# Layer-0 attention: the side work of a step placed anew, and ScalarE's first ring eviction of a half moved ahead of the second pair's exponentials

## The chip, the cores and the metric

The kernel runs on one core of one Trainium2 chip. The metric is the device time of one execution, in microseconds. The engines are TensorE (PE; its weight loads are listed apart as PEld), VectorE (DVE), ScalarE (ACT), GpSimd (POOL) and SyncE (SP), which here only issues DMAs. Each runs its own instruction stream in order and waits on semaphores.

## What is computed

Two layers on x of 16 x 256 x 128 (batch, rows, width), each `x = x + s * silu(g)`, with s an attention and g a mixture of experts, both on the layer-normalised x. The change touches layer 0's attention, 16 heads of 64 with two null keys per head:

```python
xn = (x - mu) * rsqrt(var + eps) * gamma
q, k, v = heads(xn @ w_q), heads(xn @ w_k), heads(xn @ w_v)
k, v = concat([nk, k]), concat([nv, v])          # two null keys and values
q = q / |q| * q_scale ;  k = k / |k| * k_scale
sim = q k^T * 8 + alibi, causal
out = softmax(sim) v                              # per head
return concat_heads(out) @ w_out
```

Then follow layer 0's experts (top 1 of 8), layer 1's attention (one head of 128) and layer 1's experts (top 2 of 8). The arithmetic is float32.

## The kernel before

Layer 0's attention runs as 16 steps, one per batch b (`step` on each engine). Steps 0 to 5 come first, then layer 0's experts, then steps 6 to 15, into which layer 1's norms, gate and routing are woven (steps 7 and later; `RANK_STEP` are the steps 10, 12 and 14). A step has eight pairs of heads c = 0 to 7, in four halves d of two pairs each. In step b the attention of batch b runs, and beside it side work for other batches, in the same queues:

- The ring. Two PSUM banks take turns for the projections of x (`("unit", u, 2)`, batch b+2: units 0 to 3 and 4 to 7 are the queries and keys of the two halves of the rows, 8 to 11 the values, for batch b+1 or b+2 by their third number) and the transposes of normalised queries and keys of batch b+1 (`("qk", i, 1)`). `RING_USES` says for each half d which uses stand in its parts 0, 1 and 2. TensorE fills a bank (L1345 units, L1364 qk), ScalarE evicts it (L1738, L1751, L1753), in the same order.
- GpSimd squares each evicted unit of batch b+2 (L1128, two buffers, so square i waits for the sums of square i-2), VectorE sums each square (`sums`, L1932), and after the eighth makes the seeds of the inverse roots (`seeds`, L1939 to L1945). At the start of its next step GpSimd does Newton's rounds (L1138, 12 small operations) and multiplies queries and keys by the roots (L1143, eight products); each product lets one `qk` transposition go.
- The shares of batch b-1. VectorE computes the reciprocal sums and the null keys' shares (`denominators`, L2050 to L2058), TensorE transposes them (`turn_comb`, L1412), VectorE evicts them (`comb_out`, L2065). SP then writes the reciprocals to DRAM (L1036) and, when that has landed, reads them back broadcast, twice 512 KB (L1039; `spread`). GpSimd multiplies the heads' outputs by them (`scale_out`, L1167, four products). TensorE projects the scaled outputs (`project`, L1419 and L1422, four halves), VectorE evicts (`yT_out`), and in the step after, TensorE turns the result back (`turn_back`, L1430) and VectorE stores it (`y_back`, L2081).

GpSimd's order in a step is: Newton and the eight products of batch b+1; squares 0 and 1 of batch b+2; a small root for layer 1 (from step 7); `scale_out` of batch b-1; then for i = 2 to 7 square i and, in steps 1 to 4 and 11 to 15, one or two scatters of rows (`DMA_INDIRECT`, L653); at i = 6 and 7, from step 6, parts of a residual. Steps 14 and 15 have no squares.

The attention itself: `scores` of a pair (L1374) into the pair's two banks, `rows_max` on VectorE (L2032), four exponentials in two `probs` on ScalarE (L1762), `turn_p` back on TensorE (L1387) into the same banks, `turned` on VectorE (L2041), `weigh` on TensorE (L1399). Scores of pair c+2 wait for `turned(c)`, since they write its banks. TensorE's order in a half is: ring part 0, `turn_p` of the first pair and what `behind_turns` puts there, ring part 1, `turn_p` of the second pair and `behind_turns`, ring part 2, scores of the next two pairs, `weigh` of these two.

## Time and profile before

| | |
|---|---|
| median of 3 runs | 1071.03 us (1065.3 to 1072.23) |
| the profiled execution's own time | 1065.73 us |
| its span | 1063.9 us |
| mean granted TensorE clock | 0.978 |
| busy: TensorE, its weight loads | 956.1 us (90%), 705.6 us (66%) |
| busy: VectorE, ScalarE, GpSimd | 706.5 (66%), 634.2 (60%), 649.6 us (61%) |

Steps 0 to 5 lie at about 75 to 315 us, layer 0's experts at 315 to 403, steps 6 to 15 at 403 to 815, layer 1 behind. In the rows below, "L" with a number is a line of the kernel, "arena" is the large SBUF buffer that holds most tiles, "bank" a PSUM bank; what stands in square brackets at the end of a row is how long the engine stood idle ahead of it and what ended that.

### The profile page before, as it was taken

Reading aid. Unit: us, or ns where it says so; the run is one execution under the profiler, and the core shown is the slowest. Engines: PE = TensorE matmul, PEld = TensorE weight load, DVE = VectorE, ACT = ScalarE, POOL = GpSimd, SP = SyncE. Lnnn points to the kernel's source line nnn. Section 1 sums busy time; section 2 is a strip of 40 time slices with the busy share of each in tenths; the row PEclk is TensorE's granted clock in tenths of the full one; section 3 lists DMA queues with packets and bytes.
Section 4 is the critical chain, followed back from the end, with each engine's and each line's share of the span. In section 5 each row is a group of like instructions: output and inputs, shape, how many; then the busy total and the mean of one; then the engine's idle time right before and its main releaser. Section 6 shows DMA issues by size and latency. Waiting matters only on the chain.

```text
span 1063.9 us, 21196 instructions
## 1 busy us (share of the span) xinstructions
PE 956.1 (90%) x6330; PEld 705.6 (66%) x6330; DVE 706.5 (66%) x2589; ACT 634.2 (60%) x1945; POOL 649.6 (61%) x803
## 2 busy tenths in 40 slices
PE   5698799999989988999999999899888999999965
PEld 2475566566658876666655665566556888899964
DVE  6988776886773334868778778687876473445634
ACT  4467766766754457677676766657665455344432
POOL 4663777788755543676676568788745651455540
PEclk9889999999998999999999999999999999999998
DMA  9300202202326783032030230212223034778758
GB/s 295 72 6 6 41 26 64 70 26 63 85 98 179 215 232 87 6 74 59 27 64 8 62 69 26 67 39 66 56 57 75 31 86 133 227 230 233 213 171 237
DMA packets 95442, 103.17 MB, mean 97 GB/s; under 512 B 10095, under 2 KB 83030, under 8 KB 95088
## 3 DMA queue, kind: packets, MB, share of 16 engines
q1 hardware_dynamic: 88752, 89.36, 32.7%
q0 software_dynamic: 6592, 12.65, 3.4%
q8 instruction: 44, 0.72, 0.3%
q14 instruction: 54, 0.44, 0.2%
HBM read 77.54 MB, written 23.50 MB: 95 GB/s over the span
## 4 chain that ended last, share of the span: by engine, by line
PE 52%; DVE 16%; ACT 11%; issue 8%; DMA 5%; POOL 4%; SPq 3%; DVEq 0%; POOLq 0%; ACTq 0%
PE bank L1345 11%; ACT arena L1762 7%; PE bank L821 7%; PE bank L832 6%; PE bank L1374 6%; PE bank L1422 5%; PE bank L1387 4%; PE bank L1399 4%; DVE arena L2032 3%; PE bank L1364 2%; DMA arena<-in_b 2%; DVE arena L2041 2%; ACT arena L1738 2%; DVE arena L2058 2%; DVE arena L1932 1%
## 5 line engine op out<-in xcount | busy, mean ns | idle before, releaser
L1762 ACT ACTIVATE arena<-arena 128x128 f32<-128x128 f32 (+1 forms) x512 | 225.8, 443 | 114.9 <-DVE arena L2032 114.9
L1128 POOL TENSOR_TENSOR arena<-arena 128x512 f32<-128x512 f32 x128 | 133.5, 1048 | 142.7 <-ACT arena L1738 103.9
L2032 DVE CUSTOM_DVE_ANT_0 arena<-bank,arena 128x128 f32<-128x128 f32 (+1 forms) x512 | 178.5, 415 | 61.4 <-PE bank L1374 61.0
L1345 PE MATMUL bank<-arena 128*128 128x512 f32 x384 | 207.8, 634 | 6.2 <-ACT arena L1738 4.6
L1738 ACT ACTIVATE arena<-bank 128x512 f32<-128x512 f32 x192 | 112.8, 588 | 61.0 <-PE bank L1345 60.8
L2041 DVE COPY arena<-bank 128x384 f32<-128x384 f32 x256 | 131.0, 549 | 20.6 <-PE bank L1387 20.2
L1387 PEld LDWEIGHTS bank<-const,arena 128*128 128x128 f32 x768 | 89.7, 142 | 63.0 <-issue 35.1
L1143 POOL TENSOR_TENSOR arena<-arena 128x512 f32<-128x512 f32 x128 | 129.6, 1049 | 1.3
L782 POOL DMA_INDIRECT expert_out<-arena x71 | 71.3, 1004 | 91.1 <-DVE arena L921 42.4
L1387 PE MATMUL bank<-const,arena 128*128 128x128 f32 x768 | 114.1, 279 | 12.3 <-ACT arena L1762 12.0
L1932 DVE TENSOR_REDUCE arena<-arena 128x8 f32<-128x512 f32 x128 | 85.6, 680 | 54.1 <-POOL arena L1128 53.7
L1364 PEld LDWEIGHTS bank<-const,arena 128*128 128x128 f32 x512 | 61.2, 147 | 76.4 <-issue 39.2
L867 ACT ACTIVATE arena<-bank,arena 128x256 f32<-128x256 f32 (+1 forms) x160 | 58.8, 450 | 85.5 <-PE bank L821 85.5
L653 POOL DMA_INDIRECT expert_rows<-XN,slots x92 | 91.8, 998 | 27.3 <-issue 20.0
L1374 PE MATMUL bank<-arena 64*128 64x128 f32 (+1 forms) x1024 | 103.0, 340 | 1.2 <-DVE arena L2041 1.2
L1364 PE MATMUL bank<-const,arena 128*128 128x128 f32 x512 | 83.2, 288 | 20.9 <-POOL arena L1143 20.6
L1399 PE MATMUL bank<-arena 128*64 128x256 f32 (+1 forms) x1024 | 97.3, 332 | 0.0
L1762 ACT ACTIVATION_READ_ACCUMULATOR arena<-arena 128x1 f32 x512 | 96.2, 188 | 0.0
L1167 POOL TENSOR_TENSOR arena<-arena 128x512 f32<-128x512 f32 x64 | 79.6, 1274 | 17.5 <-DMA arena<-recip_rows 17.5
L1374 PEld LDWEIGHTS bank<-arena 64*128 64x128 f32 x1024 | 72.7, 188 | 26.1 <-issue 17.0
L1399 PEld LDWEIGHTS bank<-arena 128*64 128x64 f32 x1024 | 63.5, 137 | 39.6 <-issue 20.9
L1345 PEld LDWEIGHTS bank<-arena 128*128 128x128 f32 x384 | 63.5, 196 | 36.4 <-issue 18.2
(304 smaller groups left out, 1663.3 us busy)
## 6 DMA issues: line engine op xcount, KB each, us to landing
arena<-in_wp SPq DMA_DIRECT2D x40, 514.0 KB
arena<-recip_rows SPq DMA_DIRECT2D x30, 512.0 KB, 6.6
XN<-in_wp SPq DMA_DIRECT2D x24, 514.0 KB
arena<-expert_rows SPq DMA_DIRECT2D x46, 129.0 KB
arena<-in_b SPq DMA_DIRECT2D x64, 64.0 KB
arena<-expert_out SPq DMA_DIRECT2D x16, 256.0 KB, 5.3
expert_out<-fill SPq DMA_DIRECT2D x11, 338.6 KB, 7.6
expert_rows<-fill SPq DMA_DIRECT2D x1, 2644.5 KB, 21.1
```

Source lines behind the costliest of these rows:

```text
L1128: pool.tensor_tensor(sq[:, i % 2], r, r, ALU.mult).then_inc(S["sq_done"], 1)
L1143: pool.tensor_tensor(raw[:, t, 512 * k:512 * k + 512].rearrange("p (h d) -> p h d", d=DH), raw[:, t, 512 * k:512 * k + 512].rearrange("p ( ...
L1345: mm = pe.matmul(RING[bnk][:, :], xa[:, p, t * P:(t + 1) * P], wqkv[:, 512 * k:512 * k + 512], start=True, stop=True)
L1364: mm = pe.transpose(RING[bnk][:, P * c:P * c + P], raw[:, t, 512 * k + P * c:512 * k + P * c + P], ident)
L1374: mm = pe.matmul(PAIRBANK[c % 2][k][:, P * t:P * t + n], qT[r:r + 64, p, c, t * P:(t + 1) * P], kT[r:r + 64, p, c, 0:n], start=True, stop= ...
L1387: mm = pe.transpose(PAIRBANK[c % 2][k][:, P * j:P * j + P], SPb[:, c % 2, 384 * k + P * j:384 * k + P * j + P], ident)
L1399: mm = pe.matmul(OB[64 * k:64 * k + 64, N * (c % 2) + P * j:N * (c % 2) + N], Vt[:, p, j, DH * h:DH * h + DH], PTb[:, c % 2, 384 * k + N * ...
L1738: ins = act.activation(dst, src[:, :], ACT.Copy)
L1762: ins = act.activation(w, w, ACT.Exp, bias=nm[:, p, 16 * t + h:16 * t + h + 1], scale=-1.0, accum_out=den[:, p, 16 * t + h:16 * t + h + 1])
L1932: v.tensor_reduce(ss[:, t, 8 * k:8 * k + 8], sq[:, i % 2].rearrange("p (h d) -> p h d", d=DH), AX.X, ALU.add).then_inc(S["ss_done"], 1)
L2032: ins = v.tensor_tensor_reduce(out=SPb[:, c % 2, 384 * k + P * t:384 * k + P * t + n], in0=PAIRBANK[c % 2][k][:, P * t:P * t + n], in1=ali ...
L2041: v.tensor_copy(PTb[:, c % 2, 384 * k:384 * k + 384], PAIRBANK[c % 2][k][:, 0:384]).then_inc(S["pt_evac"], 1)
```

## The change

- `RING_USES`: unit 3 and qk 6 move from part 2 of d = 1 to parts 0 and 1 of d = 2; unit 4 from part 0 to part 1; qk 7 and unit 5 from part 1 to part 2, which then has four uses.
- The shares: `denominators` is cut into `root_sums` (behind `turned(0)`) and `shares` (behind `turned(1)`); `turn_comb` and `comb_out` move from pair 1 to pair 2.
- `turn_back` moves from behind ring part 2 of d = 0 to behind `turn_p` of pair 0, and no longer waits for `comb_evac`; `y_back` moves to behind `turned(0)`.
- The four halves of `project` move from pairs 4 to 7 (5 to 7 in steps 0, 10, 12 and 14) to pairs 6 and 7, two each. `null_at` is 5 instead of 4 in steps 10, 12 and 14.
- `ranks1` moves to behind `turn_p` and `behind_turns` of the second pair.
- ScalarE: ring part 0 is evicted behind the first pair's two `probs`, ahead of the second pair's first.
- VectorE: `norm_rows` moves ahead of `turned(0)`; sums 0 to 7 stood at pairs 2, 3, 4, 4, 5, 6, 6, 7, ahead of `turned`; now they stand at 2, 4, 4, 5, then 4 and 5 behind `turned(5)`, and 6 and 7 at pair 6 ahead of `turned(6)`, with `seeds` behind them, which stood behind `turned(7)`.

GpSimd's and SP's programs are not touched.

```diff
--- before.py
+++ after.py
@@ -79,8 +79,8 @@
 
 RING_USES = {
     0: ([("unit", 8, 1)], [("unit", 10, 1), ("qk", 0, 1)], [("qk", 1, 1), ("unit", 0, 2), ("qk", 2, 1)]),
-    1: ([("qk", 3, 1)], [("unit", 1, 2), ("qk", 4, 1)], [("unit", 2, 2), ("qk", 5, 1), ("unit", 3, 2), ("qk", 6, 1)]),
-    2: ([("unit", 4, 2)], [("qk", 7, 1), ("unit", 5, 2)], [("unit", 6, 2), ("unit", 7, 2)]),
+    1: ([("qk", 3, 1)], [("unit", 1, 2), ("qk", 4, 1)], [("unit", 2, 2), ("qk", 5, 1)]),
+    2: ([("unit", 3, 2)], [("qk", 6, 1), ("unit", 4, 2)], [("qk", 7, 1), ("unit", 5, 2), ("unit", 6, 2), ("unit", 7, 2)]),
     3: ([("unit", 9, 1)], [("unit", 11, 1)], [])}
 NFOUR = NPAIR // 2
 
@@ -324,7 +324,7 @@
 
         def null_at(b):
 
-            return 4 if isinstance(b, int) and (b == 0 or b in RANK_STEP) else 3
+            return 4 if isinstance(b, int) and b == 0 else 5 if isinstance(b, int) and b in RANK_STEP else 3
 
         def ring_use(b, use):
 
@@ -1425,7 +1425,6 @@
 
             def turn_back(b, p):
                 pe.wait_ge(S["yT_evac"], b + 1)
-                pe.wait_ge(S["comb_evac"], b + 2)
                 for t in range(2):
                     mm = pe.transpose(MISC[:, N + t * D:N + (t + 1) * D], OT[p][:, 0, t * P:(t + 1) * P], ident)
                 mm.then_inc(S["y_turned"], 1)
@@ -1453,10 +1452,10 @@
                             pe.wait_ge(S[f"xa_in{p}"], (i + 1) * 16)
                         ring_in(use, ring_bank(b, use), b, (p + use[2]) % 2)
 
-                first = null_at(b) + 1 if before else NPAIR
-
                 def behind_turns(c):
-                    if c == 1 and before and not flushed:
+                    if c == 0 and before and not (isinstance(b, int) and b < 2):
+                        turn_back(b - 2, p)
+                    if c == 2 and before and not flushed:
                         turn_comb(b - 1)
                     if isinstance(b, int) and b == 0 and c == 3:
 
@@ -1471,28 +1470,24 @@
                         if isinstance(b, int) and b == 0:
                             pe.wait_ge(S["rank_evac"], 1)
                         null_scores(1 - p)
-                    if c >= first:
-                        if c == first and more:
-                            pe.wait_ge(S["sn_step"], b * 3 + 4)
-                        project(b - 1, 1 - p, c - first)
-                        if c == NPAIR - 1 and first > 4:
-                            project(b - 1, 1 - p, 3)
+                    if c == NPAIR - 2 and before and more:
+                        pe.wait_ge(S["sn_step"], b * 3 + 4)
+                    if c >= NPAIR - 2 and before:
+                        for half in (2 * c - 2 * NPAIR + 4, 2 * c - 2 * NPAIR + 5):
+                            project(b - 1, 1 - p, half)
 
                 for d in range(NFOUR):
                     ring(d, 0)
                     turn_p(b, 2 * d)
                     behind_turns(2 * d)
                     ring(d, 1)
+                    turn_p(b, 2 * d + 1)
+                    behind_turns(2 * d + 1)
                     if g is not None and d == 1:
                         pe.wait_ge(S["comb_evac"], b)
                         pe.wait_ge(S["y_evac"], b - 1)
                         ranks1(g, MISC)
-                    turn_p(b, 2 * d + 1)
-                    behind_turns(2 * d + 1)
                     ring(d, 2)
-                    if d == 0 and before and not (isinstance(b, int) and b < 2):
-                        turn_back(b - 2, p)
-
                     if d + 1 < NFOUR:
                         for c in (2 * d + 2, 2 * d + 3):
                             pe.wait_ge(S["pt_evac"], b * 16 + (2 * c - 2))
@@ -1783,8 +1778,8 @@
                     c = 2 * d
                     probs(b, p, c, 0)
                     probs(b, p, c, 1)
+                    ring(d, 0)
                     probs(b, p, c + 1, 0)
-                    ring(d, 0)
                     probs(b, p, c + 1, 1)
                     if d:
                         out_evac(b, p, d - 1)
@@ -2046,6 +2041,10 @@
                                 nsn[:, p].rearrange("p (h n) -> p h n", n=2), ALU.subtract).then_inc(S["nsub_done"], 1)
 
             def denominators(b, p):
+                root_sums(b, p)
+                shares(b)
+
+            def root_sums(b, p):
                 v.wait_ge(S["pn_done"], b + 1)
                 v.tensor_reduce(dsum, pn.rearrange("p (h n) -> p h n", n=2), AX.X, ALU.add).then_inc(S["den_step"], 1)
                 v.wait_ge(S["den_step"], b * 2 + 1)
@@ -2053,6 +2052,8 @@
                 v.tensor_tensor(dsum, dsum, den[:, p], ALU.add).then_inc(S["den_step"], 1)
                 v.wait_ge(S["den_step"], b * 2 + 2)
                 v.reciprocal(comb[:, :, 2 * H:3 * H], dsum.rearrange("p (t h) -> p t h", t=2)).then_inc(S["rd1_done"], 1)
+
+            def shares(b):
                 v.wait_ge(S["rd1_done"], b + 1)
                 for t in range(2):
                     ins = v.tensor_tensor(comb[:, t, 0:2 * H].rearrange("p (h n) -> p h n", n=2),
@@ -2104,9 +2105,13 @@
                         tables(v, link, 0, (c - 2,))
                     if c == NPAIR - 2:
                         null_sub(b, p)
+                    if x1 and c == 0:
+                        norm_rows(x1 - 1)
                     if more == 2:
                         for i in SUMS.get(c, ()):
                             sums(b + 2, i)
+                    if c == 6 and more == 2:
+                        seeds(b + 2)
                     if routing and c == 0:
                         first_logits()
                     turned(b, c)
@@ -2124,20 +2129,23 @@
                             blocks(v, link, 0, CNT0[:, 0:8], T // BLK, (c - 1,))
                         if c in (3, 4):
                             rows(v, link, c - 1)
+                    if c == 0 and before and not (isinstance(b, int) and b < 2):
+                        y_back(b - 2)
                     if c == 0 and before and not flushed:
-                        denominators(b - 1, 1 - p)
+                        root_sums(b - 1, 1 - p)
                     if c == 1 and before and not flushed:
+                        shares(b - 1)
+                    if c == 2 and before and not flushed:
                         comb_out(b - 1)
                     if c == 3 and isinstance(b, int) and b in RANK_STEP:
                         tile_ranks(v, link, RANK_STEP[b], MISC)
                     if c == null_at(b) and more:
                         null_scores(b + 1, 1 - p)
-                    if c == 7 and more == 2:
-                        seeds(b + 2)
+                    if c == 5 and more == 2:
+                        sums(b + 2, 4)
+                        sums(b + 2, 5)
                     if isinstance(b, int) and c == 2 and b in (FB + 3, FB + 8):
                         make_mask(v, link, 8 if b == FB + 3 else 4)
-                    if x1 and c == 0:
-                        norm_rows(x1 - 1)
                     if x1 and c == 5 and b in RANK_STEP:
                         positions(v, link, RANK_STEP[b])
                     if isinstance(b, int) and b == FB + 1 and c == 5:
@@ -2152,8 +2160,6 @@
                 for d in range(NFOUR):
                     pair(2 * d)
                     pair(2 * d + 1)
-                    if d == 0 and before and not (isinstance(b, int) and b < 2):
-                        y_back(b - 2)
                     if d == NFOUR - 1 and before:
                         yT_out(b - 1, 1 - p)
 
@@ -2164,7 +2170,7 @@
                         rows_max(b + 1, 1 - p, 0)
                         rows_max(b + 1, 1 - p, 1)
 
-            SUMS = {2: (0,), 3: (1,), 4: (2, 3), 5: (4,), 6: (5, 6), 7: (7,)}
+            SUMS = {2: (0,), 4: (1, 2), 5: (3,), 6: (6, 7)}
             sums(1, 0)
             second_norm(v, 16, 4, 2)
             sums(1, 1)
```

## Rows read from the trace of the kernel before

**Rows 1.** Windows: busy time by engine, then clock, DMA share, GB/s; attention stages

```profile
75.00:315.00 240.00, 223.03 (x1468) 144.92 (x1466) 182.07 (x640) 166.38 (x533) 166.91 (x205) 0.98 0.21 53
...
403.00:815.00 412.00, 378.84 (x2598) 252.42 (x2597) 309.46 (x1127) 279.21 (x914) 280.41 (x361) 1.00 0.22 50
```

**Rows 2.** Waits of TensorE, whole span: waiter, releaser, total us, times, longest

```profile
PE bank L1364 <- POOL arena L1143: 20.6, 13, 7.0
PE bank L1412 <- DVE arena L2058: 12.3, 13, 2.2
...
PE bank L1374 <- DVE arena L2041: 1.2, 2, 0.8
```

**Rows 3.** Timeline of TensorE, batch 3: start, duration, operation, idle before

```profile
197.57 0.65 PE L1364 MATMUL bank<-const,arena 128*128 128x128 f32 x4 [1.04 <-POOL arena L1143]
...
205.78 0.94 PE L1387 MATMUL bank<-const,arena 128*128 128x128 f32 x6
```

**Rows 4.** Timeline of GpSimd, batch 3

```profile
204.48 1.04 POOL L1128 TENSOR_TENSOR arena<-arena 128x512 f32<-128x512 f32 x1
...
210.77 4.96 POOL L1167 TENSOR_TENSOR arena<-arena 128x512 f32<-128x512 f32 x4 [0.35 <-DMA arena<-recip_rows]
...
228.49 1.03 POOL L1128 TENSOR_TENSOR arena<-arena 128x512 f32<-128x512 f32 x1 [0.31 <-DVE arena L1932]
...
232.34 4.62 POOL L1138 TENSOR_TENSOR arena<-arena 128x64 f32<-128x64 f32 x12 [0.36 <-DVE arena L1945]
```

**Rows 5.** Timeline of VectorE, batch 3

```profile
200.42 0.40 DVE L2065 COPY arena<-bank 48x256 f32<-48x256 f32 x1
...
206.67 0.69 DVE L1932 TENSOR_REDUCE arena<-arena 128x8 f32<-128x512 f32 x1
207.28 1.01 DVE L2041 COPY arena<-bank 128x384 f32<-128x384 f32 x2
```

**Rows 6.** The reciprocals: timeline of SP and GpSimd (batches 3, 15), landing of reads

```profile
200.85 0.32 SPq L1036 DMA_DIRECT2D recip_rows<-arena  x1
202.28 1.30 SPq L1039 DMA_DIRECT2D arena<-recip_rows  x2
...
790.78 0.33 SPq L1036 DMA_DIRECT2D recip_rows<-arena  x1
...
800.28 4.97 POOL L1167 TENSOR_TENSOR arena<-arena 128x512 f32<-128x512 f32 x4 [9.07 <-DMA arena<-recip_rows]
...
arena<-recip_rows SPq DMA_DIRECT2D x30, 512.0 KB, 6.6
```

**Rows 7.** Timelines of TensorE and GpSimd, batches 2 and 13

```profile
155.64 0.66 PE L1364 MATMUL bank<-const,arena 128*128 128x128 f32 x4 [0.94 <-POOL arena L1143]
...
169.84 4.96 POOL L1167 TENSOR_TENSOR arena<-arena 128x512 f32<-128x512 f32 x4
...
711.01 0.63 PE L1364 MATMUL bank<-const,arena 128*128 128x128 f32 x4 [1.55 <-POOL arena L1143]
...
724.83 4.95 POOL L1167 TENSOR_TENSOR arena<-arena 128x512 f32<-128x512 f32 x4
```

**Rows 8.** Timelines of TensorE and ScalarE, batch 8

```profile
491.52 0.63 PE L1364 MATMUL bank<-const,arena 128*128 128x128 f32 x4 [0.96 <-POOL arena L1143]
...
493.57 0.38 PE L1412 MATMUL bank<-const,arena 128*48 128x128 f32 x2 [0.76 <-DVE arena L2058]
...
505.58 1.12 PE L1345 MATMUL bank<-arena 128*128 128x512 f32 x2 [0.25 <-ACT arena L1738]
...
516.64 1.63 ACT L424 ACTIVATE XN<-RA,small 128x128 f32<-128x128 f32 x4
...
519.28 1.58 PE L1374 MATMUL bank<-arena 64*128 64x128 f32 x16
```

**Rows 9.** Windows around the start of batch 12, columns as in rows 1

```profile
660.00:664.00 4.00, 2.27 (x9) 0.89 (x8) 3.93 (x16) 4.00 (x18) 3.37 (x9) 1.00 0.01 2
664.00:672.00 8.00, 6.94 (x42) 5.00 (x42) 5.62 (x16) 3.80 (x8) 8.00 (x9) 0.79 0.09 29
```

## The prediction

> **What bounds the kernel now.** The change lives in the sixteen attention steps of layer 0, so I began with the stage windows. In 75–315 us (steps 0 to 5) TensorE is busy 223 of 240 us, in 403–815 us (steps 6 to 15) 379 of 412, at a clock of 0.98 and 1.00 [rows 1]: the stream of matmuls sets the pace, and all that a reordering can win there is the 50 us that TensorE stands idle. The table of waits says for what: 20.6 us for GpSimd's normalising product (L1143), 12.3 us for the shares on VectorE (L2058) [rows 2]. Both recur once per step (13 times each). So I took one step, batch 3, and followed who makes TensorE wait. The transposes qk 0 start at 197.57 after 1.04 us of waiting for GpSimd [rows 3]. GpSimd is a chain without air from the scaling by the reciprocals (`scale_out`, L1167) at 210.77 through the squares, the scatters and Newton's steps at 232.34 to the next product; all that stands in it is 0.31 us for sums and 0.36 us for the seeds. And that chain begins with a wait of 0.35 us for the DMA of the reciprocals [rows 4]. The loop of such a step is therefore: qk 0, `comb_out`, the DMA, `scale_out`, squares, seeds, Newton, next qk 0. In batch 3 the DMA is on it with no slack at all.
>
> **The part that costs: `comb_out` one pair later.** Before, `comb_out` runs at 200.42 to 200.82, 3.25 us after qk 0 [rows 3, 5]. Now `turn_comb` stands behind the transposes of pair 2, and VectorE takes it after `sums(0)` and `turned(2)`. `sums(0)` needs square 0, which ends at 204.48 + 1.04 = 205.52, 7.95 after qk 0 [rows 4]; then 0.6 for the sums (206.67 to 207.28), 0.95 for `turned(2)` and 0.4 for `comb_out` [rows 5]: 9.9 after qk 0. TensorE is there in time: without the wait for the shares the transposes of pair 2 (0.94 us at 205.78, [rows 3]) end some 7.4 after qk 0. So SP issues the reciprocals 6.6 us later.
>
> How long they then take: where GpSimd waits for them, issue and end of the wait are known. Batch 15 gives 790.78 to 800.28 (9.5 us), batch 3 200.85 to 210.77 (9.9) [rows 4, 6]. The median landing of one of the two reads, 6.6 us after an issue at 202.28, would make 8.0 [rows 6]. I take 9.5 and keep 8.0 and 9.9 for the range. The data are then there at 9.9 + 9.5 = 19.4 us after qk 0; before, `scale_out` began at 13.2. Nothing else covers this: in GpSimd's order squares 2 to 7, the scatters and the next normalisation all stand behind `scale_out`, and the diff leaves that order alone.
>
> Steps with scatters (2, 3, 4 and 11, 12, 13; step 1 waits longer for its slots and is left out): the first of the six has `scale_out` at 169.84, 14.2 us after qk 0 at 155.64, the last at 724.83, 13.8 after 711.01 [rows 7]; over the six the mean is 14.4 us. That makes 19.4 − 14.4 = 5.0, less 0.6 for the two waits that the earlier seeds take out: 4.4 us a step, **26 us** in six.
>
> Steps without scatters (5, 7 to 10) have air on GpSimd, but the late start reaches TensorE on another way. `sums(1)` and `sums(2)` stand ahead of `turned(4)`. Counted from qk 0 (491.52 in batch 8): scaling 19.4 to 24.35 (4.96, [rows 4]), square 2 to 25.4, sums to 26.05, `turned(4)` to 27.05, and only then may scores of pair 6 write that bank. TensorE got there at 519.28, 27.8 after qk 0 [rows 8]; now it lacks 0.8 (shares), 0.5 (two evictions of 0.25), 0.3 (`turn_back`, ahead of qk 0 now) and 2.5 (two projections of 1.6 and 0.9, moved to pair 6), and is there at 23.7. Four uses in a row in part 2 of d = 2 stand behind ScalarE's normalisation of four tiles (1.63 us, [rows 8]), which may hold it to 25.5; that wait hides in the same stall. Scores 6 wait up to 3.3 us, scores 7 another 0.9 for `turned(5)` behind `sums(3)`, the transposes of pair 6 0.4, since `sums(4)` and `(5)` now run ahead of its row maxima. 4.6 against the 1.0 + 0.8 + 0.5 us of waits that go: I take +2 us a step, **10 us** in five (bounds −1.8, if the stall is nil, and +2.4).
>
> **The parts that cost nothing or win.** The wait of `turn_back` and that of `turn_comb` go, in all steps (priced above). Seeds at pair 6 ahead of `turned(6)` free GpSimd 0.4 us sooner, but place `turned(6)` behind square 7; the four projections at pairs 6 and 7 (4.3 us) give TensorE work that long ahead of the next scores, which hides it; without them it would cost the 2.4 us by which square 7, sums and seeds come later. ScalarE's eviction ahead of the third exponential moves 0.5 us between neighbours; where it waits for the 0.5 us unit matmul, the last exponential comes 0.5 later, under projections or qk 0. `norm_rows` first (1.2 us) and `root_sums` ahead of `turned(1)` fit before row maxima 2. `null_at`, `ranks1`, the ring's moves: the same work in another order, 0. Batches 14 and 15 carry no squares; there the waits for product and shares (1.0 and 0.8, once) go, with little behind them: **−2 us**.
>
> Sum: 26 + 10 − 2 = +34 on the profiled execution's 1065.7 us (a span of 1063.9 and 1.8 around it): 1100. That execution lies 5.3 us under the median of the runs, 1071.0; I put the median of the changed kernel between, at **1102 us**.
>
> **Rivals.**
> *The clock falls at the new stalls.* TensorE would stand still for the 4.4 us by which a scatter step grows, most of it in d = 2 and 3. Batch 12 shows what a smaller heap of waits did: in 660–664 us it was busy 2.27 of 4 us, and in the 8 us behind it the granted clock was 0.79: part of that time the engine ran at 1.2 instead of 2.4 GHz [rows 9]; 8 x 0.21 = 1.7 us lost. Against it: the same two waits in other steps left the clock at 1.00. Six to eleven drops make +10 to +19: 1112 to 1121, counted from 1102. The Trainium skill says of this, in "TensorE: Matmul & The Clock Gate", Part 1, that the slow level is the default, that activity releases it and idleness brings it back. By that rule every stalled step would pay; the trace agrees only for some steps.
>
> *The reciprocals land sooner.* With 8.0 us each scatter step loses 1.5 less (17 in six), the other five +0.5 (2.5): 17 + 2.5 − 2 = +17.5, 1083 to 1088. For it: SP's queue and the DMA rings have less beside them a pair later. Against: the measured chains lie at 9.5 and 9.9, in steps with quite different neighbours.
>
> *The other side: the waits simply go.* If the reciprocals came before GpSimd asks for them, TensorE would win the waits for product and shares, 20.6 + 12.3 less 7.0 for the one long wait of the start: −26, 1040 to 1045. It decides from 13.2 − 9.9 = 3.3 us of transfer on; a third of the shortest that was measured. Some mixture, in which the five free steps win 1.8 each and the others lose 2.5, ends near no change, 1064 to 1075.
>
> **Chances.** Forecast as summed (1090 to 1112): 0.60. Clock: 0.17. Sooner: 0.12, of which two thirds are more than 1% slower. Near no change: 0.06. Waits go: 0.05. A measurement of this kernel can tell about 1%, here 1060 to 1082, from no change. Faster by over 1%: 0.05; within: 0.10; slower: 0.85. The range from 1080 to 1120 leaves out the last two cases and the ends of the clock and sooner ones, 0.2 together.
>
> **What would show it.** Right: GpSimd waits at L1167 for the DMA in every step but 1 and 6, by 4 to 6 us, the issue of the reciprocals some 10 us after qk 0 and steps 3 and 4 some 5.5 us longer each, from one qk 0 to the next; TensorE waits for VectorE's L2041 ahead of scores 6 and 7 (L1374; 1.2 us in the whole run before, [rows 2]); the waits for the shares gone. Wrong: no idle time ahead of L1167; or the issue at under 5 us after qk 0; or steps as long as before. If they shrink in steps 7 to 10 and grow elsewhere, the stall on `turned(4)` is the mis-sized term.

## The result and the profile after

| | before | after |
|---|---|---|
| median of 10 runs each | 1070.95 us | 1147.28 us (1143.53 to 1153.1) |
| the profiled execution, its span | 1065.73, 1063.9 us | 1145.87, 1144.1 us |
| mean granted TensorE clock | 0.978 | 0.947 |
| busy: TensorE, GpSimd | 956.1, 649.6 us | 996.0, 649.4 us |

The changed kernel takes 1.072 times as long, with an interval of 1.0691 to 1.075: 76 us more, where 31 were forecast. The sign and the mechanism came as forecast. The size did not.

The page of the kernel after, its busy times and the clock row (40 slices of the span, tenths of full speed):

```profile
PE 996.0 (87%) x6330; PEld 721.8 (63%) x6330; DVE 695.9 (61%) x2589; ACT 634.6 (55%) x1945; POOL 649.4 (57%) x803
...
PEclk9899898989988999999999997979898999999998
```

The same 6330 matmuls keep TensorE busy for 40 us longer, because it runs more often at the lower of its two levels. GpSimd does the same work in the same busy time.

Waits after, of TensorE and of GpSimd (waiter, releaser, total us, times, longest):

```profile
PE bank L1374 <- DVE arena L2036: 46.9, 26, 4.4
PE bank L1387 <- ACT arena L1757: 20.8, 44, 2.3
...
PE bank L1364 <- POOL arena L1143: 6.5, 1, 6.5
...
PE bank L1412 <- DVE arena L2059: 4.4, 2, 4.2
...
POOL arena L1167 <- DMA arena<-recip_rows: 109.1, 15, 17.2
```

Against [rows 2]: the two waits at which the change aims are gone (GpSimd's product 20.6 to 6.5, shares 12.3 to 4.4). In their place TensorE waits 46.9 us, where it was 1.2, for `turned` (L2036; L2041 before) ahead of the scores. Behind that stands GpSimd's wait for the reciprocals, 109.1 us in 15 steps.

One step, batch 3, in the order of its chain: GpSimd's first product, TensorE's qk 0 and turns of pair 2, VectorE's `comb_out`, SP's issue, `scale_out`, `sums(2)` and behind it `turned(4)`, the scores of pairs 6 and 7, the next first product and the next qk 0.

```profile
203.53 8.05 POOL L1143 TENSOR_TENSOR arena<-arena 128x512 f32<-128x512 f32 x8
...
206.09 0.60 PE L1364 MATMUL bank<-const,arena 128*128 128x128 f32 x4
...
213.53 0.94 PE L1387 MATMUL bank<-const,arena 128*128 128x128 f32 x6
...
215.94 0.41 DVE L2066 COPY arena<-bank 48x256 f32<-48x256 f32 x1
...
216.38 0.32 SPq L1036 DMA_DIRECT2D recip_rows<-arena  x1
...
226.19 4.94 POOL L1167 TENSOR_TENSOR arena<-arena 128x512 f32<-128x512 f32 x4 [8.01 <-DMA arena<-recip_rows]
...
232.15 0.69 DVE L1927 TENSOR_REDUCE arena<-arena 128x8 f32<-128x512 f32 x1 [8.70 <-POOL arena L1128]
232.76 1.01 DVE L2036 COPY arena<-bank 128x384 f32<-128x384 f32 x2
...
233.82 0.93 PE L1374 MATMUL bank<-arena 64*128 64x128 f32 x8 [4.31 <-DVE arena L2036]
236.06 1.66 PE L1374 MATMUL bank<-arena 64*128 64x128 f32 x8 [1.31 <-DVE arena L2036]
...
251.79 2.04 POOL L1143 TENSOR_TENSOR arena<-arena 128x512 f32<-128x512 f32 x2
...
254.13 0.60 PE L1364 MATMUL bank<-const,arena 128*128 128x128 f32 x4
```

The forecast loop is all there. From qk 0 to the issue 10.3 us pass (forecast 9.9), the transfer takes 9.8 (9.5), so `scale_out` starts 20.1 after qk 0 (19.4); before it was 13.2 [rows 3, 4]. But qk 0 itself has slipped: it stands 2.56 us behind the first product, before 1.09. And VectorE stood 8.7 us ahead of `sums(2)`, with `turned(4)` behind it in the queue, so TensorE lost 5.6 us at the scores of pairs 6 and 7. From there to the next qk 0 it did not stand again: 20.3 us of its step (233.82 to 254.13).

Step lengths, from the first product of a batch to that of the next (starts of L1143 in GpSimd's timelines), us:

| steps | before | after | growth | forecast |
|---|---|---|---|---|
| 2, 3, 4 (scatters) | 41.9, 40.6, 40.6 | 46.6, 48.3, 46.8 | 18.6 | 13 |
| 11, 12, 13 (scatters) | 44.7, 46.7, 42.6 | 53.7, 55.8, 52.9 | 28.3 | 13 |
| 5, 7, 8, 9, 10 | 40.3, 42.0, 42.2, 43.8, 42.0 | 41.5, 46.8, 45.5, 47.2, 46.8 | 17.4 | 10 |
| 1, 6 | 46.2, 130.4 | 51.3, 137.8 | 12.5 | 0 |
| ahead of step 1; from step 14 on | | | -2.7; +6.1 | 0; -2 |

These add up to the 80.2 us between the two spans. The worst are steps 11 to 13. The chain of waits of the kernel after, followed through step 11 (start, us, what; qk 0 of this step ran at 670.66, the issue at 681.32):

```profile
685.32 5.44 issue
...
692.02 3.72 POOL arena L1167 x3
695.75 1.00 POOL arena L1128
696.91 0.61 POOL expert_rows L653
...
702.55 1.06 POOL arena L1128
703.63 0.69 DVE arena L1927
704.32 1.63 DVE arena L557
...
706.41 0.46 DVE arena L2027 x3
707.21 1.87 ACT arena L1757 x8
709.12 0.88 PE bank L1387 x3
710.00 1.15 PE bank L1419 x2
711.15 3.71 PE bank L1422 x8
```

The first row is GpSimd's stand ahead of `scale_out`, which its timeline puts down to the DMA of the reciprocals (5.47 us). The chain then goes from GpSimd's squares not into the seeds and Newton's steps but into VectorE's sums of square 5, a piece of mask work, the row maxima of pair 6, ScalarE's exponentials, and from there through all that TensorE still has to do in the step. qk 0 of step 12 therefore came at 724.33, 6.49 us behind its product (717.84), as that of step 11 had come 6.48 behind its own (670.66 − 664.18); in step 13 before it was 1.2 [rows 7]. From qk 0 of step 11 on it had gone as in step 3: issue 10.66 later, `scale_out` at 690.79, 20.1 after qk 0.

Windows of the same stretch: length, TensorE's busy time and, in brackets, its instructions, the granted clock, DMA share, GB/s:

```profile
692.00:696.00 4.00, 3.46 (x13) 1.00 0.02 4
696.00:700.00 4.00, 1.76 (x10) 0.87 0.05 17
700.00:704.00 4.00, 3.11 (x18) 0.50 0.10 33
704.00:708.00 4.00, 2.61 (x12) 0.78 0.10 33
708.00:712.00 4.00, 3.42 (x10) 0.65 0.10 33
```

After 1.76 busy us of 4 the engine is at its lower level (0.50 is 1.2 of 2.4 GHz) for a whole stretch.

### The profile page after: what moved, and what is told of

Its sections match the earlier page's. It is cut to its first block, busy times and chain, and to the rows that moved or that the text cites. A ratio compares the mean times of both kernels' runs of the same rounds, so it can differ in the third digit from the quotient of the medians.

```text
span 1144.1 us, 21180 instructions
## 1 busy us (share of the span) xinstructions
PE 996.0 (87%) x6330; PEld 721.8 (63%) x6330; DVE 695.9 (61%) x2589; ACT 634.6 (55%) x1945; POOL 649.4 (57%) x803
## 4 chain that ended last, share of the span: by engine, by line
PE 31%; POOL 25%; issue 20%; ACT 8%; DVE 8%; DMA 5%; SPq 3%; POOLq 0%; DVEq 0%; ACTq 0%
PE bank L821 7%; PE bank L832 6%; POOL arena L1128 5%; POOL arena L1167 5%; POOL arena L1143 5%; ACT arena L1757 4%; POOL expert_rows L653 4%; PE bank L1345 4%; PE bank L1422 3%; POOL arena L1138 3%; PE bank L1374 2%; DMA arena<-in_b 2%; DVE arena L1927 2%; ACT arena L1733 2%; PE bank L1399 2%
## 5 line engine op out<-in xcount | busy, mean ns | idle before, releaser
L1345 PE MATMUL bank<-arena 128*128 128x512 f32 x384 | 211.8, 648 | 6.8 <-ACT arena L1748 3.5
L1374 PE MATMUL bank<-arena 64*128 64x128 f32 (+1 forms) x1024 | 117.1, 368 | 46.9 <-DVE arena L2036 46.9
L2036 DVE COPY arena<-bank 128x384 f32<-128x384 f32 x256 | 129.8, 547 | 38.6 <-PE bank L1387 38.1
L1167 POOL TENSOR_TENSOR arena<-arena 128x512 f32<-128x512 f32 x64 | 79.1, 1267 | 109.1 <-DMA arena<-recip_rows 109.1
L1387 PE MATMUL bank<-const,arena 128*128 128x128 f32 x768 | 120.0, 282 | 21.5 <-ACT arena L1757 20.8
L1143 POOL TENSOR_TENSOR arena<-arena 128x512 f32<-128x512 f32 x128 | 129.7, 1049 | 1.3
L1374 PEld LDWEIGHTS bank<-arena 64*128 64x128 f32 x1024 | 77.3, 203 | 78.6 <-DVE arena L2036 65.3
L782 POOL DMA_INDIRECT expert_out<-arena x71 | 71.2, 1002 | 89.9 <-DVE arena L921 42.6
L1399 PE MATMUL bank<-arena 128*64 128x256 f32 (+1 forms) x1024 | 109.7, 362 | 0.0
L1399 PEld LDWEIGHTS bank<-arena 128*64 128x64 f32 x1024 | 70.1, 150 | 47.4 <-issue 31.7
L1364 PE MATMUL bank<-const,arena 128*128 128x128 f32 x512 | 81.6, 284 | 17.4 <-POOL arena L1143 6.5
## 6 DMA issues: line engine op xcount, KB each, us to landing
expert_rows<-fill SPq DMA_DIRECT2D x1, 2644.5 KB, 21.6
```

The source lines that it names most:

```text
L1143: pool.tensor_tensor(raw[:, t, 512 * k:512 * k + 512].rearrange("p (h d) -> p h d", d=DH), raw[:, t, 512 * k:512 * k + 512].rearrange("p ( ...
L1167: pool.tensor_tensor(o, o, rB[:, 2 * i:2 * i + 2], ALU.mult).then_inc(S["o_scaled"], 1)
L1345: mm = pe.matmul(RING[bnk][:, :], xa[:, p, t * P:(t + 1) * P], wqkv[:, 512 * k:512 * k + 512], start=True, stop=True)
L1364: mm = pe.transpose(RING[bnk][:, P * c:P * c + P], raw[:, t, 512 * k + P * c:512 * k + P * c + P], ident)
L1374: mm = pe.matmul(PAIRBANK[c % 2][k][:, P * t:P * t + n], qT[r:r + 64, p, c, t * P:(t + 1) * P], kT[r:r + 64, p, c, 0:n], start=True, stop= ...
L1387: mm = pe.transpose(PAIRBANK[c % 2][k][:, P * j:P * j + P], SPb[:, c % 2, 384 * k + P * j:384 * k + P * j + P], ident)
```

## The experiments

Theory A: the late reciprocals make the loss. Theory B: sums and seeds ahead of `turned` make it. Theory C: the orders that were costed at nothing do (ScalarE's eviction, the ring, the projections, `norm_rows`). Theory D: the clock does. Ratios are to the kernel before, run beside each on the same chip; its median was 1065 to 1071 us.

### Which part costs

**e1_comb_early**: the changed kernel with the shares' path back at its old pairs.

```diff
-                    if c == 2 and before and not flushed:
+                    if c == 1 and before and not flushed:
                         turn_comb(b - 1)
...
                         root_sums(b - 1, 1 - p)
+                        shares(b - 1)
                     if c == 1 and before and not flushed:
-                        shares(b - 1)
-                    if c == 2 and before and not flushed:
                         comb_out(b - 1)
```

> The changed kernel with one part undone: shares, turn_comb and comb_out at pairs 0 and 1 again; all else as changed. Theory A (the reciprocals are issued one pair late, land late, and GpSimd's squares, scatters and Newton's steps stand behind scale_out): the issue is back at 3 to 5 us after qk 0, GpSimd's wait at L1167 for the reciprocals falls from 109 us to under 35 (it stays in steps 14 and 15), the granted clock is back near 0.98, time 1050 to 1075. Rival B (sums and seeds ahead of turned hold TensorE by themselves): TensorE's wait for L2036 ahead of scores stays near 47 us, time over 1120. Rival C (ScalarE's eviction ahead of the third exponential): the waits for the exponentials stay near 21 us, time over 1110.

Measured 1092.63 us, ratio 1.0253 (1.0224 to 1.0282), so 4.4% of the changed kernel's time goes with these three moves (1 − 1.0253 / 1.072). The wait at L1374 is gone, and GpSimd's wait for the reciprocals fell from 109.1 us to this:

```profile
POOL arena L1167 <- DMA arena<-recip_rows: 25.9, 5, 11.1
```

Some 27 us stayed, which the theory did not foresee.

**e6_before_comb_late**, the other way round: the kernel before, with `turn_comb` and `comb_out` moved from pair 1 to pair 2 and the projections out of their way. `turn_back` there no longer waits for `comb_evac`, as in the changed kernel.

```diff
-                    if c == 1 and before and not flushed:
+                    if c == 2 and before and not flushed:
                         turn_comb(b - 1)
...
-                    if c == 1 and before and not flushed:
+                    if c == 2 and before and not flushed:
                         comb_out(b - 1)
```

> The kernel before with only turn_comb and comb_out moved from pair 1 to pair 2, and the four projections to pairs 6 and 7, which that needs room for. Everything else, also the ring, the sums and norm_rows, as before. Theory A as the prediction summed it (a scatter step loses 4.4 us, others about 2): 1092 to 1105 us against 1065. If the late reciprocals cost 55 us by themselves, as undoing them in the changed kernel gave: 1110 to 1125. If they only cost together with the other moves: 1065 to 1080.

Measured 1149.79 us, ratio 1.0737 (1.0672 to 1.0803), above all three ranges of the expectation: these moves alone cost as much as the whole change. Its waits, of TensorE and of GpSimd:

```profile
PE bank L1374 <- DVE arena L2039: 70.7, 26, 7.2
...
POOL arena L1167 <- DMA arena<-recip_rows: 104.5, 15, 13.8
```

**e12_before_proj_late**: the kernel before with the projections alone at pairs 6 and 7, which e6 contains.

```diff
-                    if c >= first:
-                        if c == first and more:
-                            pe.wait_ge(S["sn_step"], b * 3 + 4)
-                        project(b - 1, 1 - p, c - first)
...
+                    if c == NPAIR - 2 and before and more:
+                        pe.wait_ge(S["sn_step"], b * 3 + 4)
+                    if c >= NPAIR - 2 and before:
+                        for half in (2 * c - 2 * NPAIR + 4, 2 * c - 2 * NPAIR + 5):
+                            project(b - 1, 1 - p, half)
```

> The kernel before with only the four projections moved to pairs 6 and 7, two each; the reciprocals stay early. The prediction costed this move at nothing: then within 0.5% of before, and all that e6_before_comb_late lost (78 us) is the reciprocals'. If the projections are what is left in e1_comb_early (25 us over before, and neither the sums nor the ring's order took it away): 1.5 to 2.5% slower than before.

Measured 1073.18 us, ratio 1.0059 (1.0035 to 1.0084). So, if the two add up, some 6.8% of e6's 7.4% are the reciprocals'. Theory A is shown from both sides.

**e3_sums_old**: the changed kernel with sums and seeds at their old places.

```diff
-                    if c == 6 and more == 2:
-                        seeds(b + 2)
...
-                    if c == 5 and more == 2:
-                        sums(b + 2, 4)
-                        sums(b + 2, 5)
+                    if c == 7 and more == 2:
+                        seeds(b + 2)
...
-            SUMS = {2: (0,), 4: (1, 2), 5: (3,), 6: (6, 7)}
+            SUMS = {2: (0,), 3: (1,), 4: (2, 3), 5: (4,), 6: (5, 6), 7: (7,)}
```

> The changed kernel with the sums and seeds at the pairs of before; the shares stay one pair late. Theory A: GpSimd's wait at L1167 stays near 109 us and the steps with scatters stay over 45 us, from one L1143 to the next; sums(2) and sums(3) both ahead of turned(4) hold scores 6 longer, sums(5) no longer holds the row maxima of pair 6; time 1125 to 1160. Rival B: the stall ahead of scores goes, time under 1090.

Measured 1146.33 us, ratio 1.0754 (1.0712 to 1.0796): nothing gained. The wait at L1374 even grew to 61.4 us (32 times). Theory B as a cause by itself falls.

**e4_act_old**: the changed kernel with ScalarE's old order.

```diff
-                    ring(d, 0)
                     probs(b, p, c + 1, 0)
+                    ring(d, 0)
                     probs(b, p, c + 1, 1)
```

> The changed kernel with ScalarE's eviction of ring part 0 behind the third exponential again. Theory A and rival B: within 1% of the changed kernel, 1137 to 1157, since the exponentials are not what the loop passes through. Rival C: under 1120, and TensorE's 21 us of waiting for the exponentials fall below 13.

Measured 1139.65 us, ratio 1.0691 (1.0668 to 1.0714), against the 1.072 (1.0691 to 1.075) of the changed kernel: the eviction put first may cost 3 us, and the intervals overlap.

### By which way the late reciprocals cost

**e2_scale_behind3** and **e2_scale_behind5**: the changed kernel, reciprocals as late as in it, but GpSimd does squares 2 and 3 (2 to 5) ahead of `scale_out`.

```diff
-                if b:
-                    scale_out(b - 1, 1 - p)
                 for i in range(2, NQ):
                     if b + 2 < NB:
                         squares(b + 2, lambda i: ring_use(b, ("unit", i, 2)), (i,))
+                    if b and i == 3:
+                        scale_out(b - 1, 1 - p)
```

> The changed kernel with scale_out on GpSimd placed behind square 3 of a step (with its scatter, if any, behind it) instead of ahead of square 2; the shares stay one pair late. Theory A: the wait for the reciprocals at L1167 falls from 109 us to under 50, since GpSimd has two squares to do meanwhile, turned(4) no longer waits for sums(2), the stall ahead of scores 6 and 7 falls from 47 us to under 15; what is left is sums(5) ahead of the row maxima of pair 6, about 2.5 us a step. Time 1075 to 1110. Rival B: no less than 1130. Rival C: no less than 1120.

> The changed kernel with scale_out behind square 5 on GpSimd instead of behind square 1 (e2_scale_behind3 had it behind square 3, and made half the loss good for TensorE: 1122 us). The reciprocals stay as late; only nothing but squares 6 and 7 stands behind them. If their whole cost is that squares 2 to 7 wait behind scale_out: as with early reciprocals, 1085 to 1100 us. If the late transfer costs in another way too (the projections of pair 6 then wait for scale_out): 1105 to 1125.

Measured 1122.31 us, ratio 1.0511 (1.0471 to 1.0552), slower than its expectation had it, and 1100.67 us, ratio 1.0302 (1.0266 to 1.0339), at the upper end of its range. GpSimd's wait in the second:

```profile
POOL arena L1167 <- DMA arena<-recip_rows: 23.0, 3, 11.5
```

With four squares between, what is left is nearly what early reciprocals leave (1.0253). The transfer costs because the squares of batch b+2 (and the scatters between them), which don't need it, stand behind an instruction that does.

**e16_sums_behind**: the changed kernel with the sums out of the way of scores 6 and 7.

```diff
-                    if c == 5 and more == 2:
-                        sums(b + 2, 4)
-                        sums(b + 2, 5)
...
-            SUMS = {2: (0,), 4: (1, 2), 5: (3,), 6: (6, 7)}
+            SUMS = {2: (0,), 4: (1,), 6: (2, 3, 4, 5, 6, 7)}
```

> The changed kernel, the reciprocals as late as in it, with the sums of squares 2 to 5 taken out of VectorE's way to scores 6 and 7: sums 1 ahead of turned(4), none at pair 5, sums 2 to 7 at pair 6 ahead of turned(6). Theory A1 (the late reciprocals cost through VectorE's queue: sums 2 and 3 stand ahead of turned(4) and (5), scores 6 wait for these, and 13 to 20 us of TensorE's step stand behind scores 6): the waits at L1374 go and the time falls to 1095 to 1125 us. Theory A2, the prediction's own loop for the scatter steps (GpSimd's chain from scale_out to Newton's steps bounds by itself): the time stays at 1130 to 1155.

Measured 1145.3 us, ratio 1.0762 (1.0727 to 1.0797). The wait at scores 6 and 7 went and came back, larger, at the first scores of the next step. Two of TensorE's waits, then GpSimd and TensorE in step 3 of this kernel:

```profile
PE bank L1374 <- DVE arena L2036: 70.2, 18, 9.0
...
PE bank L1364 <- POOL arena L1143: 7.5, 2, 7.0
```

```profile
211.19 8.07 POOL L1143 TENSOR_TENSOR arena<-arena 128x512 f32<-128x512 f32 x8
...
213.86 0.60 PE L1364 MATMUL bank<-const,arena 128*128 128x128 f32 x4
...
233.19 4.94 POOL L1167 TENSOR_TENSOR arena<-arena 128x512 f32<-128x512 f32 x4 [7.25 <-DMA arena<-recip_rows]
...
258.82 1.04 POOL L1143 TENSOR_TENSOR arena<-arena 128x512 f32<-128x512 f32 x1
...
254.46 2.94 PE L1374 MATMUL bank<-arena 64*128 64x128 f32 x16 [6.72 <-DVE arena L2036]
```

The time is in A2's range, but the trace does not show A2's reason. GpSimd does run from 233.19 to 258.82 without a stop longer than 0.3 us, and the step is 47.6 us long. But if GpSimd's chain closed the loop, TensorE would stand for the first product and do qk 0 some 1.1 us behind its start, as before the change. Here qk 0 comes 2.67 us behind it (213.86 − 211.19), 2.74 in the next step, and the whole run has two waits for that product, where the kernel before had 13. So TensorE's step still closes the loop: sums 2 to 7 now stand ahead of `turned(6)`, which frees the bank that the next step's first scores write. GpSimd's chain alone would make 46.1 us here, an estimate from these rows (1.1 to qk 0, 19.3 on to `scale_out`, 25.6 to the next product). So there are two loops, one through GpSimd's Newton steps, one through VectorE's sums and the rest of TensorE's step; in step 3 they differ by some 1.5 us, and moving the sums along the second did not open it. Elsewhere the move gave and took: steps 11 to 13 are 2.6 to 4 us shorter than in the changed kernel, steps 1, 2 and 8 some 2 us longer.

### The clock

**e9_warm** and **e13_warm_small**: the changed kernel with 8 (3) extra matmuls, whose results are not used, ahead of scores 6 and again ahead of the turns of pair 6, in eleven steps (the wait for `sn_step` that guards their bank moves ahead with them).

```diff
+                    if d == 2 and before and more == 2 and g is None:
+                        pe.wait_ge(S["sn_step"], b * 3 + 4)
+                        for _ in range(8):
+                            pe.matmul(MISC[:, N:2 * N], wqkv[:, 0:P], wqkv[:, 0:N], start=True, stop=True)
...
                     ring(d, 0)
+                    if d == 3 and before and more == 2 and g is None:
+                        for _ in range(8):
+                            pe.matmul(MISC[:, N:2 * N], wqkv[:, 0:P], wqkv[:, 0:N], start=True, stop=True)
                     turn_p(b, 2 * d)
```

> The changed kernel with 8 extra matmuls of 128 x 256, whose results nobody reads, ahead of the scores of pair 6 and 8 ahead of the transposes of pair 6, in the steps that have no rank work: they fill part of the two places where TensorE stands longest, and cost about 0.9 us each at full clock. Theory D (after a stall TensorE runs on at the lower level, and what it does then is on the path: 37 us more at that level than before the change): the mean clock rises from 0.947 to 0.965 or more and the time falls to 1115 to 1135 us. If the lower clock only fills time in which TensorE would have waited anyway: the clock rises, and the time stays at 1140 to 1160.

> As e9_warm with 3 extra matmuls instead of 8 at each of the two places. e9_warm showed what one costs: 0.47 us at full clock (two passes), so 16 a step were 7.5 us, more than the stalls they stood in. 6 a step are 2.8 us in stalls of 3 to 9 us. Theory D (the lower clock behind the stalls is on the path): the clock rises to 0.955 to 0.975 and the time falls to 1125 to 1140. If what runs at the lower level only fills time in which TensorE would have waited: 1143 to 1155.

Measured 1158.6 us, ratio 1.083 (1.0759 to 1.09), clock 0.976; and 1144.96 us, ratio 1.0762 (1.0726 to 1.0798), clock 0.964. TensorE's busy line of e9, and its groups of the extra matmuls (count | busy us, mean ns of one | idle before):

```profile
PE 1042.9 (90%) x6682; PEld 774.1 (67%) x6682; DVE 699.3 (60%) x2589; ACT 634.8 (55%) x1945; POOL 649.7 (56%) x803
```

```profile
L1483 PE MATMUL bank<-arena 128*128 128x256 f32 x176 | 39.9, 380 | 0.0
...
L1497 PE MATMUL bank<-arena 128*128 128x256 f32 x176 | 39.8, 379 | 0.0
```

Without the extra 79.7 us the kernel's own matmuls took 963 us, nearly as before the change (956), so the lower level was almost gone; and the time rose. In e13 they took 1008.8 − 32.0 = 977 us, 19 less than after, at no gain in time. The 79.7 us of added work cost only 11 us, but that doesn't say why: it may have filled room beside the chain, or part of it may have been paid by the 33 us that the clock gave back. So a loss by the clock on the path is neither shown nor excluded. In step 11 of the changed kernel the chain does pass through eight projecting records at the lower level (3.71 us at 711.15).

### What early reciprocals leave

**e5_comb_sums** is e1 with the sums of e3; **e10_comb_ring** is e1 with the old ring:

```diff
-    1: ([("qk", 3, 1)], [("unit", 1, 2), ("qk", 4, 1)], [("unit", 2, 2), ("qk", 5, 1)]),
-    2: ([("unit", 3, 2)], [("qk", 6, 1), ("unit", 4, 2)], [("qk", 7, 1), ("unit", 5, 2), ("unit", 6, 2), ("unit", 7, 2)]),
+    1: ([("qk", 3, 1)], [("unit", 1, 2), ("qk", 4, 1)], [("unit", 2, 2), ("qk", 5, 1), ("unit", 3, 2), ("qk", 6, 1)]),
+    2: ([("unit", 4, 2)], [("qk", 7, 1), ("unit", 5, 2)], [("unit", 6, 2), ("unit", 7, 2)]),
```

**e7_comb_norm** is e1 with `norm_rows` behind the shares and `y_back` behind pair 1; **e8_comb_sums_norm_act** is e7 with the edits of e3 and e4.

```diff
-                    if x1 and c == 0:
-                        norm_rows(x1 - 1)
                     if more == 2:
                         for i in SUMS.get(c, ()):
...
-                    if c == 0 and before and not (isinstance(b, int) and b < 2):
-                        y_back(b - 2)
...
+                    if x1 and c == 0:
+                        norm_rows(x1 - 1)
...
                     pair(2 * d + 1)
+                    if d == 0 and before and not (isinstance(b, int) and b < 2):
+                        y_back(b - 2)
```

> The changed kernel with shares, turn_comb and comb_out back at pairs 0 and 1 (as in e1_comb_early, 1092.6 us) and, beside that, sums and seeds back at their old places. What e1 leaves of the slowdown is some 27 us. Theory B (the sums of squares 4 and 5, now ahead of the row maxima of pair 6, make the exponentials and so TensorE's transposes of pair 6 wait): 1068 to 1080 us. If the rest lies elsewhere (the ring's order, or norm_rows and y_back ahead of the shares): 1087 to 1097 us.

> As e1_comb_early, with RING_USES as before instead of the sums: unit 3 and qk 6 back in the second half, so that squares 3 and later can start earlier. Theory C (the later ring makes squares 3 to 7 late, and the sums on VectorE with them): 1068 to 1080 us. If C is wrong: 1087 to 1097 us. Beside e5_comb_sums it tells which of the two orders holds the rest; if both come out at 1080 to 1087, they share it.

> As e1_comb_early (early reciprocals, 2.5% slower than before), with norm_rows and y_back back behind the shares and pair 1 on VectorE. e1's TensorE stands 26.3 us for the shares, before 12.3. Theory E (what e1 leaves is these two operations ahead of the shares, 1.2 and 0.4 us each step, and the reciprocals later by as much): 1.0 to 1.4% slower than before. If they cost nothing, as the prediction had it: as e1, 2.2 to 2.8%.

> As e7_comb_norm, with the sums, the seeds and ScalarE's order as before too. Left of the change are the ring's order, turn_back behind pair 0, the projections at pairs 6 and 7, and the rank work behind the turns. e12_before_proj_late gave 0.6% for the projections. If the moves simply add up: 0.4 to 1.0% slower than before. If turn_back ahead of qk 0 or the ring's order cost by themselves: 1.2 to 2%.

Measured, beside e1's 1.0253:

| kernel | us | ratio | interval |
|---|---|---|---|
| e5, old sums | 1090.92 | 1.0181 | 1.0122 to 1.0239 |
| e10, old ring | 1089.43 | 1.0179 | 1.0121 to 1.0236 |
| e7, old `norm_rows`, `y_back` | 1085.57 | 1.0166 | 1.0117 to 1.0214 |
| e8, e7 and old sums, ScalarE | 1080.94 | 1.0126 | 1.009 to 1.0161 |

No single one holds the rest. e5 and e10 came out where their expectations put the rest elsewhere (1087 to 1097 us): by ratio each takes off 0.7% from e1, barely more than the intervals, in us only 1.7 and 3.2. e7 lies between its two ranges. What is clear of the noise is e8, with the old `norm_rows`, `y_back`, sums and ScalarE's order together (1.3% less than e1), and the projections alone, which cost 0.6% (e12). So orders that the prediction costed at nothing share the rest, as theory C had it, but in small pieces that these runs do not price one by one. How the last 1.3% of e8 divide between the projections, the ring, `turn_back` ahead of qk 0 and the rank work was not taken apart.

### Are the two removed waits worth anything

**e14_before_qk1_first** is the kernel before with `turn_comb` one ring use later on TensorE, VectorE's order untouched; **e17_before_qk2_first** puts it behind qk 2; **e18_before_qk1_again** is e14 in more rounds.

```diff
-                    if c == 1 and before and not flushed:
+                    if c == 1 and before and not flushed and ('qk', 1, 1) not in step_uses(b, 0, 2):
                         turn_comb(b - 1)
...
                         ring_in(use, ring_bank(b, use), b, (p + use[2]) % 2)
+                        if use == ('qk', 1, 1) and d == 0 and part == 2 and before and not flushed:
+                            turn_comb(b - 1)
```

**e15_before_qk0_late** moves qk 0 to the head of part 2 and `turn_comb` behind it:

```diff
-    0: ([("unit", 8, 1)], [("unit", 10, 1), ("qk", 0, 1)], [("qk", 1, 1), ("unit", 0, 2), ("qk", 2, 1)]),
+    0: ([("unit", 8, 1)], [("unit", 10, 1)], [("qk", 0, 1), ("qk", 1, 1), ("unit", 0, 2), ("qk", 2, 1)]),
```

> The kernel before with turn_comb on TensorE one ring use later, behind qk 1, VectorE's order untouched: TensorE no longer stands 0.76 us a step for the shares (12.3 us in 13 waits), and the transposes are still there before VectorE takes comb_out 0.5 to 0.9 us later. If those waits are on the path: 0.3 to 1% faster than before. If the next wait takes them over (ScalarE's eviction, qk 2): within 0.3%. If the reciprocals come later by it and that costs at the rate of e6_before_comb_late (78 us for 6 to 7 us): 0.5 us later would give 0.5% slower.

> The kernel before with only turn_comb later on TensorE: behind qk 2, at the end of ring part 2, instead of behind the turns of pair 1; comb_out on VectorE then comes some 2 us later than before (6 to 7 us in e6_before_comb_late, 78 us slower; 0.5 us in e14_before_qk1_first, 0.65% faster). Theory A (each us by which the reciprocals come late lengthens the loop of the scatter steps by that us, since their GpSimd has no slack, while others have some 3 us): 6 steps by 1.5 to 2 us, less the 8 us that e14 won for TensorE: 0 to 0.8% slower than before. If the cost is proportional (78 us for 6.6 us): 1.5 to 2.5% slower. If only lateness past the second half of the step matters: 0.3 to 0.8% faster, as e14.

> The kernel before with qk 0 moved from ring part 1 to the head of part 2, behind the turns of pair 1, and turn_comb behind it: TensorE does the turns (0.8 us) while GpSimd's first product ends, and the shares are there when it has done qk 0. Both waits of each step (1.0 us for the product, 0.8 us for the shares) should go. If both are on the path: 0.8 to 1.6% faster than before. If ScalarE's evictions, now four in a row in part 2, take over: within 0.5% of e14_before_qk1_first (0.65% faster).

> The kernel of e14_before_qk1_first once more, in more rounds, since its gain was small: if it holds, 0.3 to 0.9% faster than before; if it was chance, the interval takes in 1.000.

| kernel | us | ratio | interval |
|---|---|---|---|
| e14 | 1059.27 | 0.9935 | 0.9902 to 0.9969 |
| e18, the same | 1061.11 | 0.9938 | 0.9911 to 0.9966 |
| e17 | 1063.86 | 0.9969 | 0.9939 to 1.0 |
| e15 | 1069.85 | 1.0025 | 1.0 to 1.0051 |

In e14 the wait for the shares fell, and in e18 as well (waits of TensorE, of e14, then of e18):

```profile
PE bank L1412 <- DVE arena L2060: 7.5, 14, 2.2
```

```profile
PE bank L1412 <- DVE arena L2060: 6.9, 13, 2.2
```

From 12.3 us [rows 2] that is 5 us less, and the time fell by 6 to 7, which fits a wait on the path; the version is 0.6% faster than the kernel before, in both series. It gets there by letting TensorE do something else first, while `comb_out` keeps its place on VectorE. e17's issue came at 5.05 us behind the first product in steps 2 to 5, before at 4.4; my expectation had said 2 us later, so it is no second point on the curve of lateness, only a sign that 0.7 us later cost little. e15 did not do what its expectation said. The wait for the product nearly went, but the wait for the shares grew from 12.3 us, so that TensorE stood nearly as long:

```profile
PE bank L1412 <- DVE arena L2060: 19.6, 14, 2.2
...
PE bank L1364 <- POOL arena L1143: 7.5, 4, 6.3
```

What it would be worth to be rid of both was therefore not measured.

## Why the prediction was right in its sign and wrong in its size

**The chain.** Right, down to its terms: `turn_comb` in time behind pair 2, `comb_out` 9.85 us after qk 0 in step 3 (start; forecast 9.9 for its end), the transfer 9.1 to 10.8 us in the fourteen steps that wait for it (forecast 9.5, bounds 8.0 to 9.9), the idle time ahead of L1167, the waits for L2036 ahead of scores 6 and 7, the waits for the shares gone. e6, e1 and e2 show that it makes the loss.

**The scatter steps: +4.4 forecast, 7.8 measured (46.9 in six).** This term was mis-sized, and the step that failed is its frame. I let GpSimd's chain alone carry these steps and took qk 0 as fixed to the first product, some 1.1 us behind it. In step 3 it moved to 2.56, in step 11 to 6.48. The 46.9 us come apart at qk 0 and at `scale_out` (starts in the timelines, all six steps): from qk 0 to `scale_out` 33.5 us more, 5.6 a step (forecast 5.0); from there to the next product 5.1 less, 0.85 a step (forecast 0.6); from the product to qk 0 18.5 more, 3.1 a step, where the forecast had nothing. What moved qk 0 is the second loop, which I had worked out only for the steps without scatters: `scale_out`, squares, sums ahead of `turned` or the row maxima on VectorE, scores or turns of pair 6, and behind them all that TensorE has left of the step, 20 us of it in step 3. In a scatter step the squares follow each other every 2.25 us (698.04, 700.30, 702.55 in step 11) instead of 1.04, so this loop is longer there, not shorter. In step 11 mask work of the routing stands in it too (L557, 1.71 us), in step 12 other routing work (L601, 1.77 us). In e6 qk 0 keeps its place, 1.1 to 1.2 us behind the product, and the same loop shows one stop earlier: GpSimd stands for the seeds, which are behind `turned(7)` there, 52.3 us in 15 waits (before 21.6).

**The other steps: +2 forecast, 3.5 measured (17.4 in five).** The route through `turned(4)` was right. In step 8 of e6, in which only this mechanism acts, scores 6 wait 3.15 us and scores 7 another 0.59, near the 3.3 and 0.9 that I had. But TensorE was busy 42.40 us in that step (534.92 to 582.34) at a clock of 0.96, before 39.85 (490.33 to 532.57) at 1.00. I had left the lower clock out of this sum; what it costs there was not taken apart.

**Steps 1 and 6 and the end: 0 and −2 forecast, +12.5 and +6 measured.** Step 1 was left out because it "waits longer for its slots"; it grew by 5.1. What lies in step 6 and behind step 14 I did not follow; the two longest waits of GpSimd for the reciprocals stand in steps 14 and 15 (14.36 and 17.23 us, before 5.25 and 9.07).

**The parts costed at nothing.** With early reciprocals they cost 2.5% together (e1), of which only the projections' 0.6% is priced by itself (e12). That `norm_rows` and `root_sums` "fit before row maxima 2" was argued with VectorE's time alone; but the shares stand behind it, and in e1 TensorE waits 26.3 us for them instead of 12.3. In the changed kernel this does not add up: e6, which has none of these parts but the projections, is as slow as the whole. The likely reason, which no run isolates, is that TensorE waits there for the squares anyway, so that the small losses vanish in that wait.

**The rivals.** The clock fell as that rival said, in more steps than [rows 9] shows, and the time lies past its range (1112 to 1121). That the clock is why is not shown: with most of the lower level gone the time did not fall (e9, e13), though the extra matmuls took time of their own. The Trainium skill, "TensorE: Matmul & The Clock Gate", Part 1, says that idleness brings the lower level back. The trace agrees here, where a stretch with 1.76 busy us of 4 is followed by one at a clock of 0.50. What the time then loses is not to be read from the clock alone. The reciprocals did not land sooner. Of the waits that go, the one for the shares is worth something: 0.6%, if the reciprocals are left where they were (e14).

## What to carry to other kernels

When an instruction comes late, follow every queue that stands behind it, and close the loop for each, through the other engines too: here GpSimd's squares did not need the late data, but stood behind the scaling that did; VectorE's `turned` stood behind the sums of these squares, and some 20 us of TensorE's step behind `turned`. Moving the wait along its loop (e16) or filling it (e13) won nothing, and where two loops have nearly one length, shortening one leaves the other; what works is to break the common link, either by issuing the long transfer early (e1) or by putting independent work ahead of the instruction that waits for it (e2). And a wait of the busiest engine was better removed by giving that engine the next thing to do (e14) than by moving the awaited thing a pair later.

## What the runs showed of the hardware

- A program matmul of 128 x 256 in float32 is two records in the trace and 0.45 us of TensorE's busy time (352 records and 79.7 us for 176 such matmuls in e9, at a mean clock of 0.976): I had expected a quarter of it when I sized e9.
- The two-hop transfer of the reciprocals (a write to DRAM, then two broadcast reads of 512 KB) took 9.1 to 10.8 us from issue to `scale_out` in the fourteen steps of the changed kernel in which GpSimd waited for it.
- At the lower clock level eight projecting records took 3.78 us (step 11, at 711.08, granted clock 0.50) instead of 1.89 (at 716.85, clock 1.00), exactly double; and adding work to TensorE raised the mean clock from 0.947 to 0.976 (e9).
- VectorE's L557 on 128 x 64 took 1.71 us in step 11 of the changed kernel, and at most 0.68 in the whole trace before. It ended at 705.94, just behind a square of GpSimd that ran beside it (704.80 to 705.85). So did L601 in step 12 (759.99 to 761.76, square to 761.61), L557 in step 13 (812.90 to 814.57, square to 814.52), and L557 at 647.73 in the trace before (to 648.41, square to 648.33). It looks as if such an operation has to let the square end first; no run tested it.
